# A cap on the indirect transfers that GpSimd has in flight, in a four-layer graph network

### What is the reference?

```python
h = relu(layernorm(x)); x = x + segment_sum(h[src] * weight, dst) @ W.T + b
h = relu(layernorm(x)); x = x + mlp(concat(seg_sum, seg_max, seg_mean of edge_attr by src, u))
h = relu(layernorm(x))  # relation layer: hw[etype, src] / deg[dst], summed by dst
x = x + where(deg > 0, relu(0.2 * h + 0.8 * M), h)
h = relu(layernorm(x))  # attention layer
e = leaky_relu(el[src] + er[dst]); a = softmax of e over the edges of one dst
x = x + elu(segment_sum(h[src] * a, dst))
```

### What was edited?

Every semaphore that counts indirect transfers becomes three (`FLIGHT`), and transfer j counts on semaphore j modulo 3. Before the issues 10, 20, 30, 40 and 50 of a chunk (`CHECK`), GpSimd waits for the transfer three issues back; in `fetch` it does so at every seventh. The two `gather_lead` chunks have no check. Consumers wait for three semaphores where they waited for one.

```diff
+        FLIGHT, CHECK = 3, 10
+        def await_rows(engine, sems, chunks):
+            for sem in sems:
+                engine.wait_ge(sem, 16 * (L // FLIGHT) * chunks)
...
                         pool.sem_inc(issuing, 1)
                         for j in range(L):
+                            if j and j % CHECK == 0:
+                                pool.wait_ge(gathered[s][j % FLIGHT], 16 * (L // FLIGHT) * i + 16 * (j // FLIGHT))
+                                pool.sem_inc(issuing, 1)
                             pool.indirect_dma_start(
                                 out=G[s][:, j, :], out_offset=None, in_=table,
                                 in_offset=bass.IndirectOffsetOnAxis(ap=idx[s][:, j:j + 1], axis=0)
-                            ).then_inc(gathered[s], 16)
+                            ).then_inc(gathered[s][j % FLIGHT], 16)
...
-                            dve.wait_ge(gathered[s], 16 * L * (i + 1))
+                            await_rows(dve, gathered[s], i + 1)
...
-                                act.wait_ge(gathered[s], 16 * L * (i + 1))
+                                await_rows(act, gathered[s], i + 1)
...
-                    def issue(k, s, n):
+                    def issue(k, s, n, earlier):
...
                         for j in range(L):
+                            if j and j % CHECK == 0:
+                                pool.wait_ge(scattered[s][j % FLIGHT], 16 * (L // FLIGHT) * earlier + 16 * (j // FLIGHT))
+                                pool.sem_inc(issuing, 1)
                             pool.indirect_dma_start(
                                 out=by_src, out_offset=bass.IndirectOffsetOnAxis(ap=place_i[s][:, j:j + 1], axis=0),
-                                in_=row[s][:, j, :], in_offset=None).then_inc(scattered[s], 16)
+                                in_=row[s][:, j, :], in_offset=None).then_inc(scattered[s][j % FLIGHT], 16)
...
-        def fetch(pool, rows, end, V, way, tiles_of=range(HT)):
+        def fetch(pool, rows, end, V, way, nth, tiles_of=range(HT)):
             for h in tiles_of:
+                n, at = h // TP, h % TP
+                if at == TG:
+                    pool.wait_ge(fetched[way][n][at % FLIGHT], 16 * in_class[at % FLIGHT] * (nth - 1) + 16 * (at // FLIGHT))
+                if at == 0 and n > 0:
+                    pool.wait_ge(fetched[way][n - 1][TP % FLIGHT], 16 * in_class[TP % FLIGHT] * nth)
                 pool.indirect_dma_start(out=V[:, h, :], out_offset=None, in_=rows,
```

More of the change, by code:

```diff
@@ L56, in build @@
     WAYS = 4
-    assert NCH % 6 == 0 and HT % TG == 0 and L % WAYS == 0 and NP > N and NP < 2 ** 15 and WAYS * HT <= 512
+    assert NCH % 6 == 0 and HT % TG == 0 and L % WAYS == 0 and L % 3 == 0 and NP > N and NP < 2 ** 15 and WAYS * HT <= 512
     h_table = nc.dram_tensor("h_table", [NP, D], F32, kind="Internal").ap()
@@ L168, in build @@
         lead = dict(rows=[sb(f"lead_rows{s}", [P, L, D], c=early) for s in range(2)],
-                    gathered=[semaphore(f"lead_gathered{s}") for s in range(2)])
+                    gathered=[[semaphore(f"lead_gathered{s}_{q}") for q in range(FLIGHT)] for s in range(2)])
         def gather_lead(pool, s, chunk):
@@ L175, in gather_lead @@
                                         in_offset=bass.IndirectOffsetOnAxis(ap=src_all[:, j:j + 1], axis=0)
-                                        ).then_inc(lead["gathered"][s], 16)
+                                        ).then_inc(lead["gathered"][s][j % FLIGHT], 16)
         wsum_state = sb("wsum_state", [P, D], c=early)
@@ L304, in gathered_layer @@
                 index_ready, index_loaded = sem("index_ready"), sem("index_loaded")
-                gathered = lead["gathered"] if pooled else [semaphore(f"{NAME}_gathered{s}") for s in range(2)]
+                gathered = lead["gathered"] if pooled else [
+                    [semaphore(f"{NAME}_gathered{s}_{q}") for q in range(FLIGHT)] for s in range(2)]
                 stored = [sem(f"stored{s}") for s in range(2)]
@@ L416, in _ @@
                         pool.wait_ge(pstate_ready, NC + 1)
-                        fetch(pool, scan_pool, end_src, H, 1, range(EARLY))
+                        fetch(pool, scan_pool, end_src, H, 1, 1, range(EARLY))
                 @block.vector
@@ L754, in scatter_by_source @@
                 loaded = [sem(f"loaded{s}") for s in range(2)]
-                scattered = [semaphore(f"scattered{s}") for s in range(2)]
+                scattered = [[semaphore(f"scattered{s}_{q}") for q in range(FLIGHT)] for s in range(2)]
                 (rows_ready, rows_used, split, parted, keys_loaded, matched, ranked, ones_ready, based, snapped, updated, summed,
@@ L786, in issue @@
                         for j in range(L):
+                            if j and j % CHECK == 0:
+                                pool.wait_ge(scattered[s][j % FLIGHT], 16 * (L // FLIGHT) * earlier + 16 * (j // FLIGHT))
+                                pool.sem_inc(issuing, 1)
                             pool.indirect_dma_start(
                                 out=by_src, out_offset=bass.IndirectOffsetOnAxis(ap=place_i[s][:, j:j + 1], axis=0),
-                                in_=row[s][:, j, :], in_offset=None).then_inc(scattered[s], 16)
+                                in_=row[s][:, j, :], in_offset=None).then_inc(scattered[s][j % FLIGHT], 16)
                             if j == L // 4 and n is not None:
-                                pool.wait_ge(scattered[1 - s], 16 * L * n)
+                                await_rows(pool, scattered[1 - s], n)
                                 pool.sem_inc(rows_used, 1)
@@ L798, in _ @@
                     gather_lead(pool, 1, lead_chunk)
-                    issue(0, 0, None)
+                    issue(0, 0, None, 0)
                     with pool.Fori(0, NCH // 2 - 1) as i:
[L801 to L805, removed]
+                        issue(2 * i + 1, 1, i + 1, i)
+                        issue(2 * i + 2, 0, i + 1, i + 1)
+                    issue(NCH - 1, 1, NCH // 2, NCH // 2 - 1)
+                    for s in range(2):
+                        await_rows(pool, scattered[s], NCH // 2)
                 @block.vector
@@ L945, in _ @@
                                 look_up(t, g, n)
-        fetched = [[semaphore(f"fetched{way}_{n}") for n in range(NPC)] for way in range(2)]
+        fetched = [[[semaphore(f"fetched{way}_{n}_{q}") for q in range(FLIGHT)] for n in range(NPC)] for way in range(2)]
+        in_class = [len(range(q, TP, FLIGHT)) for q in range(FLIGHT)]
         EARLY = 2 * TP
-        def fetch(pool, rows, end, V, way, tiles_of=range(HT)):
+        def fetch(pool, rows, end, V, way, nth, tiles_of=range(HT)):
             for h in tiles_of:
+                n, at = h // TP, h % TP
[3 more added lines that the diff above has]
+                    pool.wait_ge(fetched[way][n - 1][TP % FLIGHT], 16 * in_class[TP % FLIGHT] * nth)
                 pool.indirect_dma_start(out=V[:, h, :], out_offset=None, in_=rows,
-                                        in_offset=bass.IndirectOffsetOnAxis(ap=end[:, h:h + 1], axis=0)).then_inc(fetched[way][h // TP], 16)
+                                        in_offset=bass.IndirectOffsetOnAxis(ap=end[:, h:h + 1], axis=0)
+                                        ).then_inc(fetched[way][n][at % FLIGHT], 16)
         def await_group(engine, g, way, nth):
-            engine.wait_ge(fetched[way][g * TG // TP], 16 * TP * nth)
+            for q in range(FLIGHT):
+                engine.wait_ge(fetched[way][g * TG // TP][q], 16 * in_class[q] * nth)
         def await_fetch(engine, way, nth):
             for piece in fetched[way]:
-                engine.wait_ge(piece, 16 * TP * nth)
+                for q in range(FLIGHT):
+                    engine.wait_ge(piece[q], 16 * in_class[q] * nth)
         class Carry:
@@ L1173, in _ @@
                                    allow_small_or_imprecise_dtypes=True).then_inc(s_iota, 1)
-                    fetch(pool, scan_pool, end_src, VP, 1, range(EARLY, HT))
-                    fetch(pool, scan_wsum, end_dst, V, 0)
+                    fetch(pool, scan_pool, end_src, VP, 1, 1, range(EARLY, HT))
+                    fetch(pool, scan_wsum, end_dst, V, 0, 1)
                     await_fetch(pool, 1, 1)
@@ L1398, in _ @@
                                    allow_small_or_imprecise_dtypes=True).then_inc(s_node, 1)
-                    fetch(pool, scan_rel, end_dst, V, 0)
+                    fetch(pool, scan_rel, end_dst, V, 0, 2)
                     for h in range(HT):
@@ L1494, in _ @@
                                    allow_small_or_imprecise_dtypes=True).then_inc(s_iota, 1)
-                    fetch(pool, scan_att, end_dst, V, 1)
+                    fetch(pool, scan_att, end_dst, V, 1, 2)
                     await_fetch(pool, 1, 2)
```

### Where does the old version spend its time?

The page is one execution under the profiler, slowest core; times in us unless marked ns, Lnnn a source line. Parts: engine busy times, 40 slices in busy tenths (PEclk is TensorE's granted clock), DMA queues, the critical chain, the costliest instruction groups (busy, mean ns, idle before and its releaser), DMA issues. The chain is left out here.

```text
span 17287.5 us, 69907 instructions
## 1 busy us (share of the span) xinstructions
PE 2117.7 (12%) x17889; PEld 1967.6 (11%) x17889; DVE 8579.3 (50%) x7106; ACT 2764.2 (16%) x1894; POOL 12846.6 (74%) x13469
## 2 busy tenths in 40 slices
PE   1222322223222011011500000000010000000001
PEld 1112322222222010011400000000010000000001
DVE  6788988888887677777511111111141222222223
ACT  0001111111111223222311111111110111111111
POOL 6777777777777677777667777777777777777776
PEclk9997656656656555555755555555555555555555
DMA  4112111111111233333321111111131122222222
GB/s 82 54 49 72 68 68 59 68 67 59 68 66 52 99 106 116 111 112 109 109 62 54 54 52 51 54 54 54 49 47 44 50 55 55 55 52 53 55 55 49
DMA packets 613752, 1142.94 MB, mean 66 GB/s; under 512 B 331103, under 2 KB 383040, under 8 KB 571200
## 3 DMA queue, kind: packets, MB, share of 16 engines
q0 software_dynamic: 430432, 388.76, 10.5%
q10 hardware_dynamic: 34560, 436.30, 6.3%
q1 hardware_dynamic: 148704, 317.25, 5.6%
HBM read 617.82 MB, written 523.59 MB: 66 GB/s over the span
## 5 line engine op out<-in xcount | busy, mean ns | idle before, releaser
L403 POOL DMA_INDIRECT rel_G<-rel_table,rel_idx x3240 | 3064.5, 946 | 1086.7 <-issue 987.1
L787 POOL DMA_INDIRECT by_src<-H,sort_place_i x3240 | 3137.9, 968 | 987.4 <-issue 984.1
L403 POOL DMA_INDIRECT att_G<-att_table,att_idx x3240 | 3056.9, 943 | 992.7 <-issue 992.7
L403 POOL DMA_INDIRECT lead_rows<-h_table,wsum_idx x3120 | 2961.2, 949 | 1020.4 <-issue 949.9
L562 DVE SCALAR_TENSOR_TENSOR rel_Gf<-rel_Sf,rel_keep_first,rel_Gf 128x64 f32<-128x64 f32 x54 | 18.1, 334 | 3544.6 <-ACT rel_Gf L659 3544.6
L538 DVE TENSOR_TENSOR_SCAN att_near<-att_near,er_in 128x60 f32<-128x60 f32 x54 | 19.1, 355 | 3008.4 <-DMA att_G<-att_table,att_idx 3008.4
L934 PE MATMUL pG<-sort_cnt,sort_lowT 128*128 128x98 f32 x6480 | 1133.1, 331 | 102.8 <-DVE sort_prod L843 102.8
L934 PEld LDWEIGHTS pG<-sort_cnt,sort_lowT 128*128 128x128 f32 x6480 | 1025.4, 240 | 104.2 <-DVE sort_prod L843 104.2
L706 PE MATMUL wsum_C<-wsum_high,wsum_low 128*128 128x98 fp8e4 x6480 | 563.6, 282 | 3429.0 <-DVE wsum_high L440 3429.0
L706 PEld LDWEIGHTS wsum_C<-wsum_high,wsum_low 128*128 128x128 fp8e4 x6480 | 522.8, 142 | 3470.0 <-issue 3470.0
L439 DVE TENSOR_TENSOR wsum_low<-iota_b,wsum_parts 128x3840 fp8e4<-128x3840 bf16 x216 | 895.9, 4147 | 13.1 <-DVE wsum_parts L431 13.1
(11 more groups left out here) (389 smaller groups left out, 7407.9 us busy)
## 6 DMA issues: line engine op xcount, KB each, us to landing
scan_att<-att_S ACTq DMA_DIRECT2D x54, 1980.0 KB, 6.6
scan_wsum<-wsum_S ACTq DMA_DIRECT2D x54, 1920.0 KB, 6.4
sort_keys<-key_rows SPq DMA_DIRECT2D x54, 1920.0 KB
scan_pool<-pool_S ACTq DMA_DIRECT2D x72, 1440.0 KB, 5.0
scan_rel<-rel_S ACTq DMA_DIRECT2D x54, 1920.0 KB, 6.4
pool_row<-by_src SPq DMA_DIRECT2D x36, 1485.0 KB, 6.1
sort_lows<-low_rows SPq DMA_DIRECT2D x54, 960.0 KB
sort_feat<-in_attr SPq DMA_DIRECT2D x54, 960.0 KB
```

The costliest lines, as they stand in the source:

```text
L403: pool.indirect_dma_start(out=G[s][:, j, :], out_offset=None, in_=table, in_offset=bass.IndirectOffsetOnAxis(ap=idx[s][:, j:j + 1], axis=0 ...
L787: pool.indirect_dma_start(out=by_src, out_offset=bass.IndirectOffsetOnAxis(ap=place_i[s][:, j:j + 1], axis=0), in_=row[s][:, j, :], in_off ...
```

### How fast was the old version?

| what | value |
|---|---|
| time of the profiled execution | 17289.19 us, span 17287.5 us |
| GpSimd (POOL) busy | 12846.6 us, 74% |
| VectorE (DVE) busy | 8579.3 us, 50% |
| TensorE busy (PE) | 2117.7 us, 12% |
| ScalarE (ACT) busy | 2764.2 us, 16% |
| window 1300 to 5400 us (sorting): POOL, DVE busy | 3111.33 us, 3589.00 us |
| window 5400 to 8400 us (weighted sum with pooling): POOL, DVE busy | 2227.93 us, 2113.59 us |
| window 8700 to 12700 us (relation): POOL, DVE busy | 3025.09 us, 509.76 us |
| window 13000 to 17100 us (attention): POOL, DVE busy | 3082.98 us, 1005.97 us |

### Did it help?

Change in run time: +1.1%.

The kernel takes 17498.21 us (median of 6 runs, 17489.76 to 17516.23) against 17311.6 us of before in the same comparison: ratio 1.0107, 95% interval 1.0094 to 1.0120, so 187 us slower. The profiled execution spans 17490.9 us against 17287.5 us, 203.4 us more. VectorE, ScalarE and TensorE are as busy as before (8578.2, 2765.2 and 2117.6 us).

What follows compares the result with a forecast made beforehand. The prediction took GpSimd's indirect issues to bound the kernel, so that whatever lengthens one issue lengthens the run. With nothing gained and 15 us lost to late rows, 17,311 + 15 = 17,326 us, range 17,296 to 17,415.

Steps and rivals of the forecast that it cites:

- The step that a row is back 1.1 us before it is asked for: Chunk-loop checks: the row three issues back began 3.75 us earlier and lands within 2.6 us, some 1.1 us before j.
- The term of 15 us for late rows: Pooled stage: large stores of 5 us and more delay the checked row, 36 chunks x 0.4 us, about 15 us.
- The step that a check costs nothing by itself: At GpSimd's checks: this wait-and-increment form is free at chunk boundaries, the next gather starting after the usual 0.30 us.
- The way to slower that was named: GpSimd's sequencer stops running ahead after checks; 1,122 checks baring 0.1 us each: 112 us, 17,424 us; slower overall 0.35.

### Why was the prediction wrong?

- **The main cause.** The kernel became 187 us slower (ratio 1.0107) because GpSimd, which issues without a pause for 16 of the 17.3 ms, is held at checks whose row lands late behind a bulk transfer. In the profiled execution, 203 us longer, 105 us of holds are in the sort, 97 of them at the one check ahead of issue 10. With that check alone, 54 waits in all, the kernel was 112 us slower than before; with all checks but the handing back of the row buffer moved ahead of the first one, only 98 us slower in place of 187.

- **The step that a row is back 1.1 us before it is asked for failed.** The prediction took 2.6 us from a gather's start to its landing, measured in the attention stage at a moment without bulk transfers, set it against 3.75 us for three issues, and concluded that the cap hardly ever holds anything. In the sort SyncE loads 3,840 KB per chunk, and a row issued just behind those loads took up to 6.8 us, where 2.2 us are usual there. The spare time was smaller than reckoned, too: each of the 32 issues held ahead of issue 10 began 0.80 us after its row had landed, which makes at most 26 of the 97 us, so that of the 3.82 us of three issues in the sort only 3.0 us were left for the landing. With the wait six issues back instead of three, and as many checks in the chunks, the sort's holds were gone and the kernel was 29 us slower (ratio 1.0017).

- **The term of 15 us for late rows was mis-sized, and looked at the wrong stage.** It allowed 0.4 us per chunk of the pooled weighted sum, for stores that delay a row, and nothing for the sort. The pooled stage lost 36 us of idle time at its checks and the issue behind the last one (1.0 us per chunk), the first chunk of the weighted sum 20 us, the sort 105.

- **The prediction left the loads where the profile of before had them.** It priced chance meetings. But a check also stops GpSimd's sequencer, which had been eleven issues ahead: it had handed the sort's row buffer back 5.0 us after a chunk's first issue, and with the checks did so at 18.4 us. ScalarE, TensorE and VectorE of the sort wait for that buffer, and SyncE's loads follow them, so the loads moved from -0.5 us to 9.1 us, onto the check. It is a lock and no accident: with the checks moved by five issues the loads moved to 13.2 us, and 48 of 54 chunks were held at the new check (ratio 1.0127). With the buffer handed back ahead of the check the loads returned to -1.4 us and 92 of the sort's 112 us came back. With no check and the buffer as late as 19.0 us the kernel was as fast as before (ratio 1.0000): the late loads alone cost nothing.

- **The step that a check costs nothing by itself held, for a check whose row is back in time.** With the three counters and no check the ratio was 1.0005 (0.9995 to 1.0014), and in relation and attention no check waited more than 0.3 us: the rows asked for there landed after 2.3 to 3.0 us. That these two stages got off is luck of the places, though, and not for want of bulk transfers. ScalarE stores 1,920 or 1,980 KB per chunk there, 23.7 and 28.5 us after a chunk's first issue, and the rows issued beside the store took up to 5.6 us in nearly every chunk: the issues 20 and 21 in relation, 24 and 25 in attention. The checks ask for the issues 7, 17, 27, 37 and 47.

- **The way to slower that was named had the right subject and the wrong price.** It said that the sequencer, which takes instructions in ahead of the engine, might lose its lead and then add 0.1 us at each of 1,122 checks, 112 us in all. It does lose its lead, but what that costs is not spread over the checks: the delayed release of another engine's buffer moves the loads.

- **Open.** In the pooled stage 21 us, and in relation and attention 5 and 7 us, stand ahead of issue 51, one behind the last check of a chunk. They are gone without checks and with the wait six back; why they stand there, and not behind each check, was not tried. That the size of the loads sets the length of the hold rests on the timeline; no run changed it. The 27 us by which the chunk loops' issues themselves were longer were 13 us with the three counters and no check, and 6 us with all checks and the buffer handed back early; where they come from was not tried.

### What carries over to other kernels?

A cap on transfers in flight has to be set against the landing time under the heaviest traffic of the stage, not against that of a quiet moment: in the sort three issues (3.82 us) were too few, where six were enough. Time for going on after a late landing (0.8 us here) has to be counted in. A wait that is put into an in-order instruction stream also delays everything behind it in that stream: look for what other engines take from there (a buffer handed back, a flag), and put that ahead of the wait. Where transfers of two engines are coupled in a loop, take their distance in time from the trace and ask whether the change moves it, since the loop can settle just where they collide.

### What was not expected of the hardware?

The lead of GpSimd's sequencer can be read off the trace without a record of its own. A release that stood behind issue 15 came as issue 4 began (5.0 us), and moved behind issue 26 it came as issue 15 began (19.0 us): about eleven indirect issues ahead both times. The Trainium skill, "Advanced Engine Details and Errata", section "Engine Queue Depths", gives GpSimd a queue depth of 8; the two runs show a longer lead for this instruction, and the measurement decides.

Splitting one counter into three, and waiting for three where one had been, changed nothing that could be measured (1.0005). And a large load delayed small scattered writes of another queue by up to 4.6 us (6.8 against 2.2 us), while the issues themselves stayed at 0.97 us. An issue that had been held began 0.80 us after the landing it waited for, 32 times out of 32 ahead of the sort's issue 10, and 48 out of 48 when the check stood ahead of issue 15.
